# Two semaphores for the dispatch scatters, with at most two scatters in flight

## The edit

All dispatch scatters signal one of two semaphores in turn (`k % 2`). Before GpSimd issues a scatter it waits until all the earlier ones of the same semaphore have landed, so that at most two are in flight. SyncE's waits ahead of the block loads count the same scatters on the two semaphores. Data, places, instructions and their order stay.

```diff
+IN_FLIGHT = 2
...
-        s_sc = [sem(f"rows_dispatched{k}") for k in range(X1_RING)]
+        s_sc = [sem(f"rows_dispatched{k}") for k in range(IN_FLIGHT)]
...
             sp.wait_ge(s_tp, QUADS * 4)
-            for n in range(EARLY_QUADS):
-                sp.wait_ge(s_sc[(n + A_BATCH) % BATCH], 64)
+            for lane in range(IN_FLIGHT):
+                sp.wait_ge(s_sc[lane], EARLY_QUADS * 4 // IN_FLIGHT * 16)
             for n in range(4):
                 load_slots(n, rows[n])
...
                     sp.wait_ge(s_first, 2)
-                    for n in range(EARLY_QUADS, QUADS):
-                        sp.wait_ge(s_sc[(n + A_BATCH) % BATCH], 64)
+                    for lane in range(IN_FLIGHT):
+                        sp.wait_ge(s_sc[lane], QUADS * 4 // IN_FLIGHT * 16)
...
             def dispatch(n, k):
                 batch = (n + A_BATCH) % BATCH
+                lane, turn = k % IN_FLIGHT, (n * 4 + k) // IN_FLIGHT
+                wait_past(pool, s_sc[lane], turn * 16)
                 pool.indirect_dma_start(slots_dram, bass.IndirectOffsetOnAxis(pos[:, batch, k:k + 1], 0),
-                                        X1[:, batch, k, :], None).then_inc(s_sc[batch], 16)
+                                        X1[:, batch, k, :], None).then_inc(s_sc[lane], 16)
```

## The program it belongs to

```python
x = L0_attn_hidden_states
x = _layernorm(x + _L0_attn_ref(x, ...))
# _L0_ffn_ref, the experts:
gate_logits = jnp.einsum('bsd,ed->bse', x, gate_w) + gate_b + expert_bias
top_idx = jnp.argmax(gate_logits, axis=-1)
out = jnp.zeros_like(x)
for e in range(NUM_EXPERTS):
    mask = (top_idx == e)[..., None].astype(x.dtype)
    h = jax.nn.relu(jnp.einsum('bsd,df->bsf', x, w1[e]) + b1[e])
    y = jnp.einsum('bsf,fd->bsd', h, w2[e]) + b2[e]
    out = out + mask * y
x = _layernorm(x + out)
```

## The kernel as it stood

| | |
|---|---|
| time, three runs | 261.52, 264.13, 264.15 us (median 264.13) |
| the profiled execution | 261.48 us, span 259.8 us |
| mean granted TensorE clock | 0.968 |
| TensorE busy | 236.6 us, 91% |
| VectorE, ScalarE, GpSimd busy | 69%, 68%, 45% |
| TensorE busy from 160 to 168 us | 3.69 of 8 us |
| dispatch scatters (L568) | 32, 959 ns mean, started from 138.1 to 179.3 us |
| output stores (L576) | 39, 983 ns mean |

### Its profile

One profiled execution on the slowest core, in us unless ns is written; L12 is line 12 of the kernel. 1 busy time (PEld: TensorE's weight loads), 2 busy tenths in 40 slices (PEclk: granted clock), 3 DMA queues, 4 the chain that ended last, 5 costly groups with the idle time before them and its releaser, 6 DMA issues.

```text
span 259.8 us, 8865 instructions
## 1 busy us (share of the span) xinstructions
PE 236.6 (91%) x2759; PEld 212.3 (82%) x2760; DVE 180.0 (69%) x585; ACT 176.9 (68%) x497; POOL 116.0 (45%) x175
## 2 busy tenths in 40 slices
PE   8999979999998989999998999289989999999960
PEld 4888868888886778788798999179989999999960
DVE  2889995998334868788744778835877656576672
ACT  4989999828699657657655755227667876677640
POOL 6000000400006757767315577775346665666555
PEclk9999999999999999999999999659999999999995
DMA  6587974619901999999493411647747676677510
GB/s 196 193 339 289 364 307 151 281 57 326 303 3 49 306 296 289 327 318 316 107 379 113 121 57 52 215 114 230 212 146 191 180 200 177 197 200 209 168 40 0
DMA packets 53627, 52.07 MB, mean 200 GB/s; under 512 B 4543, under 2 KB 42945, under 8 KB 53218
## 3 DMA queue, kind: packets, MB, share of 16 engines
q1 hardware_dynamic: 50866, 46.66, 58.5%
q0 software_dynamic: 2304, 4.34, 4.7%
q10 hardware_dynamic: 432, 0.79, 0.9%
HBM read 38.17 MB, written 14.05 MB: 201 GB/s over the span
## 4 chain that ended last, share of the span: by engine, by line
PE 64%; DVE 10%; ACT 9%; DMA 6%; issue 5%; POOL 4%; SPq 1%; DVEq 0%; ACTq 0%; POOLq 0%
PE banks L1308 13%; PE banks L1502 11%; PE banks L1512 9%; PE banks L1386 6%; ACT BR L676 5%; PE banks L1400 4%; PE banks L1396 4%; PE banks L1373 3%; PE banks L1457 3%; PE banks L1291 3%; POOL dispatched_rows L568 3%; DMA X<-dispatched_rows 2%; PE banks L1494 2%; DMA dispatched_rows<-TR,CR 2%; PE banks L1434 2%
## 5 line engine op out<-in xcount | busy, mean ns | idle before, releaser
L1308 PE MATMUL banks<-Wx,XT 128*128 128x256 f32 x256 | 59.9, 380 | 1.9 <-ACT Z L647 1.6
L809 ACT ACTIVATE Z<-banks,BR 128x128 f32<-128x128 f32 x156 | 44.6, 369 | 19.6 <-PE banks L1502 19.4
L1308 PEld LDWEIGHTS banks<-Wx,XT 128*128 128x128 f32 x256 | 48.4, 190 | 9.3 <-issue 2.2
L576 POOL DMA_INDIRECT out<-X x39 | 38.3, 983 | 28.5 <-POOL RE L559 14.3
L516 POOL TENSOR_TENSOR Wx<-BR,RE 128x384 f32 (+1 forms) x32 | 31.8, 1014 | 39.9 <-PE banks L1308 26.5
L1502 PE MATMUL banks<-Z 128*128 128x128 f32 x312 | 43.0, 283 | 0.0
L1512 PE MATMUL banks<-BR,Z 128*128 x312 | 41.1, 276 | 1.3 <-DVE X L1232 1.3
L1502 PEld LDWEIGHTS banks<-Z 128*128 128x128 f32 x312 | 39.3, 198 | 0.4 <-issue 0.3
L1512 PEld LDWEIGHTS banks<-BR,Z 128*128 128x128 f32 x312 | 37.8, 192 | 1.6 <-issue 1.6
L568 POOL DMA_INDIRECT dispatched_rows<-TR,CR x32 | 30.7, 959 | 18.3 <-DVE CR L1157 9.7
L723 ACT ACTIVATE RE<-banks 128x256 f32<-128x256 f32 x32 | 12.3, 385 | 15.7 <-PE banks L1386 15.6
(11 more groups left out here) (221 smaller groups left out, 445.0 us busy)
## 6 DMA issues: line engine op xcount, KB each, us to landing
TR<-kernel_rows SPq DMA_DIRECT2D x32, 512.0 KB, 6.2
Z<-w SPq DMA_DIRECT2D x39, 256.0 KB
dispatched_rows<-TR SPq DMA_DIRECT2D x3, 2310.0 KB, 8.7
X<-dispatched_rows SPq DMA_DIRECT2D x39, 66.0 KB, 2.8
XT<-hidden_t SPq DMA_DIRECT2D x10, 256.0 KB, 3.1
RE<-decay_and_turns SPq DMA_DIRECT2D x2, 1024.0 KB, 5.5
BR<-w SPq DMA_DIRECT2D x1, 2048.0 KB, 8.2
dispatched_rows<-TR SPq DMA_DIRECT2D x1, 1848.0 KB, 7.6
```

The lines of the kernel that those rows point to most:

```text
L576: pool.indirect_dma_start(out_rows, bass.IndirectOffsetOnAxis(XS[:, n % ROWS_RING, TOKEN_COL:TOKEN_COL + 1].bitcast(U32), 0), F[:, slot, : ...
L809: last = nc.scalar.activation(HT[:, j, c * P:c * P + P], bank[UP_BANKS[j]][:, c * P:c * P + P], ACT.Relu, bias=B1[:, bass.ds(experts[j] * ...
L1308: last = mm(bank[X_BANKS[k]][:, j * CHAN:(j + 1) * CHAN], XT[:, slot, at:at + CHUNK], Wx[:, tap, :], start=(tap == 0), stop=(tap == TAPS - 1))
```

## Measured

New time over old: 1.0145, so slower.

The changed kernel takes 267.11 us (median of 10, 265.99 to 268.0), the kernel before 263.36 us in the same comparison; the ratio is 1.0145, 95% interval 1.0111 to 1.018, so about 3.8 us slower. The profiled execution of the changed kernel took 268.48 us (span 266.8), slower than all ten of these, and its first dispatch scatter started 2.56 us later than in the trace of before, ahead of anything that the change touches. So the two traces are compared from the first dispatch scatter on (138.10 us before, 140.66 after).

What follows compares the result with a forecast made beforehand. The prediction took the chain through GpSimd's scatters, the twentieth's landing and the loads behind it, then the stores, as the bound: 4 + 3 = 7 us, less a little absorbed by TensorE's waits, giving 270.5 us, range 266 to 276.

Steps and rivals of the forecast that it cites:

- The tight wait as the cause: GpSimd's scatters: waiting for the last but one to land makes each take 1.55 us instead of 1.26.
- the two terms: Delays summed to 7 us: 4 at the twentieth scatter's landing, ahead of TensorE's first block, and 3 through the output stores.
- The gate makes the twentieth scatter late, and the first block with it: GpSimd's first 20 scatters: 1.55 us each instead of 1.26, twentieth start near 170; TensorE's first block needs their rows.
- the mis-sized term: GpSimd's wait ahead of a scatter: 0.8 us beyond the 2.3 us landing, so two scatters take about 3.1 us.
- The twentieth landing 4 us late, by the slower pace and by the landings under the weight loads: Twentieth scatter lands near 172.6 instead of 168.52; two or three landings under weight loads cost about 2 us each.
- The last scatter pushed near 191 us, the first store near 193: Other twelve scatters at 1.55 to 1.8 us: last start near 191 instead of 179.30, first store near 193 instead of 185.17.
- Some 3 us more at the end through the stores: Output stores follow at a fixed pace and later block loads wait for their landings: some 3 us more reach the end.
- The strongest way to the other side: Scatters: semaphores already past, landings shorter with fewer in flight, 4.38 us falling to 2.3; ends 2 us earlier, at 262 us.

## Afterwards

### Why the prediction was right, and where a step missed

The change slowed the kernel from 263.36 to 267.11 us (ratio 1.0145, 1.0111 to 1.018). I had forecast slower, 270.5 us with 266 to 276: the side and the range held, the size was too large, 6.4 us for a measured 3.8. The tight wait as the cause held as well, but one of the two terms came about in another way than I said, and the time lies in the lower part of a wide range.

The main cause: each scatter is held until the last but one has landed, and wherever a landing takes 3 to 5 us, GpSimd stands still. Its idle time ahead of the 32 scatters grew from 18.3 to 28.9 us, 19.1 of it ended by a landing. That delays the landing of the twentieth scatter, which TensorE's first block needs, by 2.0 us, and the last scatter by 10.8 us, behind which the output stores stand. With waits for the fourth-last landing instead, all else the same, the ratio was 0.9973 (0.9928 to 1.0018): the cost is the tight wait, not its instruction or the shared semaphores.

The slow landings are of two kinds. The 2.0 us at the twentieth landing come from ahead of the weight loads: the eleventh scatter was late by 1.84 us already, 1.4 of it because the ninth took 3.7 us to land, and with the weight loads cut to an eighth in both kernels the first rows were still loaded 2.4 us late. The lateness of the last scatter comes in the main from the collision with the weight loads: the last 12 took 20.62 us from first to last, 16.48 with the loads cut, 13.89 without the waits. With that cut the changed kernel was 1.003 to 1.006 of its base, but part of this is slack that the cut makes ahead of the first block, so it is not shown how the 3.8 us divide between the two kinds.

The steps of the prediction:

- **The gate makes the twentieth scatter late, and the first block with it: right, the size of one term wrong.** I put a wait at 0.8 us beyond the landing, by the 0.84 us between the signal of VectorE and the scatter, and so each scatter at 1.55 us. After a landing GpSimd goes on in 0.27 us: a scatter that lands in 2.3 us gives a period of about 1.28 us, against 1.26 ungated. The wait is next to free until a landing is slow. The 0.84 us were read behind a signal of VectorE, a wait with an instruction of its own, which the scatters' new wait has not. This was the mis-sized term: the forecast had the twentieth start 31.9 us after the first, it started after 30.13.
- **The twentieth landing 4 us late, by the slower pace and by the landings under the weight loads: the size and the source wrong.** It was 2.0 us. Of the 4.1 us by which it started late, 2.1 came from slow landings under the loads, and these came back whole, as the twentieth itself now landed in 2.26 us where it had taken 4.38. What stayed was there by the sixteenth scatter (1.95 us late), ahead of the loads, through the slow ninth landing that I had not foreseen. With the waits on the first 20 alone the kernel was 1.0079 (1.0049 to 1.011) of before, about 2 us.
- **What I left out: TensorE's clock.** Its granted clock was 0.50 while it waited for the rows, and it came back to full between 36 and 38 us after the first scatter in the kernel before, between 40 and 42 us in the changed one. So a start that was 2.34 us late became a first result that was 3.2 us late.
- **The last scatter pushed near 191 us, the first store near 193: right in time.** From the first scatter that is 52.9 and 54.9 us; they came at 52.01 and 54.00. That is luck, two errors that cancel: the waits cost less than I said, and the slow landings more.
- **Some 3 us more at the end through the stores: too large.** The whole change lost 0.66% more than the waits on the first 20 alone, about 1.7 us. With the waits on the last 12 alone the ratio was 1.0027 (0.999 to 1.0064). I had overlooked a slack: before, the third store waited for its block, 3.53 us after the second, where the stores' own pace is 2.0. Late scatters use up that gap first. It is only with the first part together, where the last scatter ends 10.8 us late, that they reach beyond it: the third store is then 5.2 us late, against 3.4 with the first 20 gated alone, and the tenth is 5.2 us late as well, since the stores follow at 2.0 us. The last store is 4.5 us late in that trace, 3.3 with the first 20 gated alone and 0.2 with the last 12 alone.
- **The strongest way to the other side**, a shorter landing of the twentieth, did happen, and gave back half of what the waits took, no more.

The profile's busy time of a scatter, 0.96 us, is only its issue; what the change waits for is the landing, 2.3 us after the start or more. The Trainium skill says this in Perfetto Trace Analysis, section DMA Instruction — SWDGE (GPSIMD): the profiler's end is where the descriptors have been generated, not where the data has been moved. The trace agrees, with 0.96 against 2.3 us. On the collision, the Trainium skill's DMA: Bandwidth & Descriptors, section Queues, rings and completion order, says that each engine takes its queues in turn, a packet at a time. That the scatters get faster when the weight loads shrink agrees with it; no run here shows the turns themselves.

What stays open: the ninth scatter, which started about 12.5 us after the first, landed only after some 3.7 us and held the eleventh by 1.7 us, while the DMA engines were busy 22% and then 12% of the time. In the changed kernel with the weight loads cut the eleventh was held too, by 1.9 us, and with the waits on the first 20 alone by 1.85. In the kernel before, the ninth landed in 2.3 us and the tenth in 3.0, and nobody waited for them. What holds that landing is not shown. One thing fits: in every trace a single packet of a DMA queue marked "instruction" runs 14.0 to 14.8 us after the first scatter. In the changed kernel from 153.2 to 157 us (packets, MB, share of the time of 16 engines):

```profile
q8 instruction: 1, 0.02, 1.7%
```

That share is 1.0 us of one engine's time. Four of the seven traces have such a packet inside the second scatter too, some 2.5 us after the first, and where its landing was measured in these it took 3.3 to 3.4 us, against 2.3 in the three without. No run took the packet away. The two parts measured alone add up to 1.06%, the whole is 1.45%; the intervals overlap, and the trace gives the rest to the two parts acting together.

### What to carry to other kernels

A bound on transfers in flight is priced from the slow landings in the stage, not from the median: with two in flight and an issue of 1.26 us, a landing of 2.3 us is free and one of 4.9 us stops the engine. Four in flight cover landings up to about 4 x 1.26 us, an estimate from the issue rate, and cost nothing here. A slow landing that the old kernel has as well costs the new one nothing where the old one waits for it too, as at the twentieth scatter; a slow one that nobody waited for, as the ninth, is paid in full. And before adding up delays, look for the gap further down the chain (here between the second and third store) which takes the first of them.

### What the runs showed of the hardware

- GpSimd resumed 0.27 us after a scatter's landing, a landing at 167.93 and the next scatter at 168.20, while after a signal of VectorE it took 0.84 us, with an instruction of its own for that wait. Which of the two differences makes this was not tried.
- Scatters landed in 2.3 us when the engines were quiet, with the wait and without. At an issue every 1.26 us no more than two are in flight then in either kernel, so whether fewer in flight land sooner was not tried.
- Under the weight loads landings of up to 4.9 us were seen in the changed kernel and of up to 4.4 us before. With the loads cut to an eighth the same three scatters of the kernel before went from 3.5, 4.3 and 4.4 us to 2.3, 2.4 and 2.3.

```profile
DMA to landing us min/median/max: 2.3/3.0/4.9
```

The line is that of the changed kernel's 32 scatters; before, it is 2.3, 2.3 and 4.4.

- TensorE's granted clock was 0.50 while it waited for the first rows, and came back to 1.00 between 36 and 38 us after the first scatter before, between 40 and 42 us in the changed kernel.
